# Earlier task table, earlier weight loads and one-unit turns in a routed expert stage on one core

### Which function is being tuned?

```python
logits = jnp.einsum('bsh,eh->bse', x, router_w)              # 800 tokens, H = 512, E = 8
weights, indices = jax.lax.top_k(jax.nn.softmax(logits, axis=-1), 2)
weights = weights / (weights.sum(axis=-1, keepdims=True) + 1e-06)
h13 = jnp.einsum('bsh,ehi->bsei', x, w13)                     # I = 1024
gate, up = jnp.split(h13, 2, axis=-1)
y = jnp.einsum('bsei,eih->bseh', jax.nn.silu(gate) * up, w2)
y_sel = jnp.take_along_axis(y, indices[..., None], axis=2)
out = (y_sel * weights[..., None]).sum(axis=2)                # times tanh(g), added to x
```

### Which lines change?

- VectorE makes the entries of the task table before it waits for the token columns of task 0, and reads the table back before it makes the routing weights. TensorE does the two small matmuls of the table ahead of the first `gate_up`, not behind it.
- SyncE's weight loads for task 1 wait for the list of task 1, not for the gather of its rows.
- The first unit has its own order of `silu`, `split_hi` and `split_lo` on ScalarE and VectorE.
- An odd unit gathers and turns one unit of rows and weights, not two. Its two scatter-adds stay.
- GpSimd reads the next list at the end of a turn, not at the start of the next; its drain stays in the turns of pairs and is gone from those of odd units.

```diff
@@ SyncE
-            sp.wait_ge(S["gathered"], 32)
+            sp.wait_ge(S["list_in"], 16)
@@ TensorE
-            def make_table():
-                pe.wait_ge(S["tabs_made"], 10)
-                ...
+            pe.wait_ge(S["tabs_made"], 10)
+            pe.matmul(scp[0:1, 64:64 + TILES], ones[0:E, 0:1], tabs[:, 5, :], start=True, stop=True)
+            pe.matmul(scp[0:1, 128:128 + TILES], e_col[:], tabs[:, 6, :], start=True, stop=True).then_inc(S["table_done"], 1)
...
+            def turn_x(t, k, step=1):
+                pe.wait_ge(S[f"gathered{k}"], 16 * t)
...
-                turn_x(t + 1, 0)
+                turn_x(t + 1, 0, 1 if pair_next else 2)
                 down(t, 1)
-                pe.wait_ge(S["hl_done"], 8 * t + 14)
-                turn_x(t + 1, 1)
+                if pair_next:
+                    pe.wait_ge(S["hl_done"], 8 * t + 14)
+                    turn_x(t + 1, 1)
@@ ScalarE, odd units
-                x_hi(t + 1)
+                x_hi(t + 1, 0, 2)
@@ ScalarE, task 0
+            def first_single():
+                silu(0, 0)
+                split_hi(1, 0, 0)
+                silu(0, 1)
+                split_hi(1, 1, 0)
+                silu(0, 2)
+                h_hi(0, 0)
+                h_hi(0, 1)
+                split_hi(1, 2, 0)
+                silu(0, 3)
+                h_hi(0, 2)
+                h_hi(0, 3)
+                x_hi(1, 0)
+                split_hi(1, 3, 0)
+                x_hi(1, 1)
+                for unit in range(4, 9):
+                    split_hi(1, unit, 0)
+                y_out(0, 0, 4, 2)
+                split_hi(1, 9, 0)
@@ VectorE
-            make_tabs()
+            read_table()
             make_weights()
-            read_table()
...
             def first_single():
-                split_lo(0, 4)
-                split_lo(0, 5)
+                for unit in (4, 5, 6, 7):
+                    split_lo(0, unit)
                 h_mul(0, 0)
-                split_lo(0, 6)
-                split_lo(0, 7)
+                split_lo(0, 8)
                 h_mul(0, 1)
-                split_lo(0, 8)
+                split_lo(0, 9)
                 h_mul(0, 2)
                 h_lo(0, 0)
                 h_lo(0, 1)
-                split_lo(0, 9)
+                split_lo(1, 0)
                 h_mul(0, 3)
+                split_lo(1, 1)
...
@@ GpSimd
-            with pool.Fori(1, tasks_end) as t:
-                entries_stay(t)
-                read_list(row_of(t + 1))
+            entries_stay(1, 2)
+            read_list(row_of(2))
+
+            def task(t, units):
                 hold(S["xg_turned"], 2 * t + 2)
-                gather(t + 1)
-                gather_weights()
+                gather(t + 1, units)
+                gather_weights(units)
                 add_rows(t)
                 entries_pass(t)
-                pool.drain()
+                entries_stay(t + 1, units)
+                read_list(row_of(t + 2))
+                if units == 2:
+                    pool.drain()
+
+            with pool.Fori(1, pairs_end) as t:
+                task(t, 2)
+            with pool.Fori(pairs_end, tasks_end) as t:
+                task(t, 1)
```

More of the change, by code:

```diff
@@ L50, in gated_block @@
     assert NQ * 2 * QW * 4 <= 8192 and 4 * D == P and ROWS % LP == 0 and LP <= SQ and ROWS // LP * 3 <= 2 * P and SK % 2 == 0 and HK <= 512 and NSM == O_G + 2
-    assert CAP == STEPS * U2 and 2 * T > (E + 1) * U and 2 + (2 * T // U + E) // 2 + E // 2 < TILES and U <= P and U2 <= QW
+    assert CAP == STEPS * U2 and 2 * T > (E + 1) * U and 2 + (2 * T // U + E) // 2 + E // 2 < TILES - 1 and U <= P and U2 <= QW
     mask = mask.bitcast(U8).rearrange("(p n) -> p n", p=P)
@@ L209, in gated_block @@
         w_hi w_lo gu_done silu_done h_done ht_done hh_done hl_done y_half y_done y_ready
-        list_in first_in weight_in gathered yw_free ent_kept ent_copied y_added last_added xg_turned xh_done xl_done""".split()
+        list_in first_in weight_in0 weight_in1 gathered0 gathered1 yw_free ent_kept ent_copied y_added last_added xg_turned xh_done xl_done""".split()
         S.update({n: sem(n) for n in names2})
@@ L466, in _ @@
             pick_rows(NB - 1, range(HC)).then_inc(S["rows_picked"], 1)
-            def make_table():
-                pe.wait_ge(S["tabs_made"], 10)
[L470 to L475, removed]
+            pe.wait_ge(S["tabs_made"], 10)
[3 more added lines that the diff above has]
+                pe.wait_ge(S[f"gathered{k}"], 16 * t)
                 for c in range(HC):
                     mm = pe.transpose((scp, kvp)[k][:, c * U:(c + 1) * U], xg_k[k][:, c * P:(c + 1) * P], ident[0:U, 0:U])
-                mm.then_inc(S["xg_turned"], 1)
+                mm.then_inc(S["xg_turned"], step)
             def gate_up(t, q):
@@ L517, in down, with single @@
                     mm.then_inc(S["y_done"], 2)
-            def single(t, aside=None):
+            def single(t, pair_next):
                 gate_up(t, 0)
-                if aside is not None:
-                    aside()
                 gate_up(t, 1)
@@ L581, in _ @@
             pe.sem_inc(S["xg_turned"], 2)
-            single(0, make_table)
+            single(0, True)
             pairs_end, tasks_end = task_ends(pe)
@@ L586, in _ @@
             with pe.Fori(pairs_end, tasks_end) as t:
-                single(t)
+                single(t, False)
         @block.scalar
@@ L708, in first_x_hi, with x_hi @@
                 act.activation(xTh[:, :, 0:U], rows0.rearrange("p (c s) -> p c s", c=HC)[:, :, 0:U], ACT.Copy).then_inc(S["xh_done"], 2)
[L710 to L714, removed]
+            def x_hi(t, k, step=1):
+                act.wait_ge(S["xg_turned"], 2 * t + k + 1)
+                act.activation(xTh[:, :, k * U:(k + 1) * U], (scp, kvp)[k][:, 0:HC * U].rearrange("p (c s) -> p c s", c=HC), ACT.Copy
+                               ).then_inc(S["xh_done"], step)
             def silu(t, q):
@@ L785, in pair @@
                     split_hi(t + 1, unit, t)
-                x_hi(t + 1)
+                x_hi(t + 1, 0)
+                x_hi(t + 1, 1)
                 split_hi(t + 1, 2 * NQ, t)
@@ L796, in _ @@
             act.wait_ge(S["xn2_put"], 16 * NB)
-            single(0)
+            first_single()
             pairs_end, tasks_end = task_ends(act)
@@ L1018, in _ @@
                                      ).then_inc(S["tabs_made"], 1)
+            dve.wait_ge(S["cums_made"], 5)
+            dve.tensor_scalar(tabs[:, 0, :], t_num, cums[:, 0:1], None, ALU.is_ge).then_inc(S["tabs_made"], 1)
+            dve.tensor_scalar(tabs[:, 2, :], t_num, cums[:, 4:5], nt[:, 2:3], ALU.is_equal, ALU.mult).then_inc(S["tabs_made"], 1)
+            dve.tensor_scalar(tabs[:, 3, :], t_num, float(U2), cums[:, 6:7], ALU.mult, ALU.add).then_inc(S["tabs_made"], 1)
+            dve.wait_ge(S["tabs_made"], 6)
+            dve.scalar_tensor_tensor(out=tabs[:, 1, :], in0=t_num, scalar=cums[:, 5:6], in1=tabs[:, 0, :], op0=ALU.is_lt, op1=ALU.mult
+                                     ).then_inc(S["tabs_made"], 1)
+            dve.wait_ge(S["tabs_made"], 7)
+            dve.tensor_tensor(tabs[:, 4, :], tabs[:, 3, :], tabs[:, 1, :], ALU.mult).then_inc(S["tabs_made"], 1)
+            dve.tensor_tensor(tabs[:, 6, :], tabs[:, 1, :], tabs[:, 2, :], ALU.add).then_inc(S["tabs_made"], 1)
+            dve.wait_ge(S["tabs_made"], 8)
+            dve.scalar_tensor_tensor(out=tabs[:, 5, :], in0=tabs[:, 2, :], scalar=cums[:, 7:8], in1=tabs[:, 4, :], op0=ALU.mult, op1=ALU.add
+                                     ).then_inc(S["tabs_made"], 1)
             dve.sem_inc(S["h_done"], 2 * NQ)
@@ L1025, in _ @@
             dve.sem_inc(S["yw_free"], 1)
[L1027 to L1040, removed]
             def read_table():
@@ L1047, in read_table, with x_lo @@
                 dve.sem_inc(S["tiles_ready"], 1)
[L1049 to L1054, removed]
+            def x_lo(t, k, step=1):
+                dve.wait_ge(S["xh_done"], 2 * t + k + 1)
+                cols = slice(k * U, (k + 1) * U)
+                dve.tensor_tensor(xTl[:, :, cols], (scp, kvp)[k][:, 0:HC * U].rearrange("p (c s) -> p c s", c=HC),
+                                  xTh[:, :, cols].bitcast(F32), ALU.subtract).then_inc(S["xl_done"], step)
             def h_mul(t, q):
@@ L1099, in single @@
                 h_lo(t, 3)
-                x_lo(t + 1)
+                x_lo(t + 1, 0, 2)
                 split(6, 7)
@@ L1114, in first_single @@
                 h_lo(0, 1)
-                split_lo(0, 9)
+                split_lo(1, 0)
                 h_mul(0, 3)
+                split_lo(1, 1)
                 h_lo(0, 2)
                 h_lo(0, 3)
-                split_lo(1, 0)
-                x_lo(1)
-                for unit in range(1, W_UNITS):
+                x_lo(1, 0)
+                split_lo(1, 2)
+                x_lo(1, 1)
+                for unit in range(3, W_UNITS):
                     split_lo(1, unit)
@@ L1133, in pair @@
```

(23 more changed lines are left out.)

### What did one profiled run look like?

One profiled execution on the slowest core, in us unless ns is written; L12 is line 12 of the kernel. 1 busy time (PEld: TensorE's weight loads), 2 busy tenths in 40 slices (PEclk: granted clock), 3 DMA queues, 4 the chain that ended last, 5 costly groups with the idle time before them and its releaser, 6 DMA issues.

```text
span 412.0 us, 7882 instructions
## 1 busy us (share of the span) xinstructions
PE 365.9 (89%) x2532; PEld 296.9 (72%) x2532; DVE 265.6 (64%) x495; ACT 223.6 (54%) x346; POOL 168.3 (41%) x244
## 2 busy tenths in 40 slices
PE   3879799987914999999999999999999999997982
PEld 3335355465713899799899889989979987876761
DVE  3340857876505899657557656747765756896787
ACT  1123246656506827556556456655555566795764
POOL 3630668787150360471171072053135218145173
PEclk9966699999675999999999999999999999999997
DMA  7995779822139799777677587568568667989841
GB/s 246 360 367 194 274 257 361 334 71 68 17 72 402 277 367 407 253 232 227 218 199 213 201 252 224 182 222 215 191 241 231 196 221 196 354 317 319 308 153 25
DMA packets 22075, 97.47 MB, mean 237 GB/s; under 512 B 5622, under 2 KB 6873, under 8 KB 12586
## 3 DMA queue, kind: packets, MB, share of 16 engines
q1 hardware_dynamic: 14426, 85.71, 58.6%
q0 software_dynamic: 5872, 8.27, 10.0%
q10 hardware_dynamic: 1760, 3.28, 2.4%
HBM read 90.56 MB, written 8.07 MB: 239 GB/s over the span
## 4 chain that ended last, share of the span: by engine, by line
PE 64%; DMA 9%; issue 9%; POOL 7%; DVE 6%; ACT 2%; POOLq 1%; ACTq 1%; SPq 0%; DVEq 0%
PE turnA L551 14%; PE turnB L551 14%; PE scp L565 8%; PE kvp L565 7%; DMA out_dram<-yw_b,ent 6%; PE kvp L324 5%; DVE w13l L936 2%; DMA xn<-in_x_dram 2%; DMA ent_next<-lists_d 2%; POOL ent_next L1294 2%; DVE w2l L936 2%; PE turnA L377 2%; PE turnA L362 1%; POOL out_dram L1310 1%; PE turnA L490 1%
## 5 line engine op out<-in xcount | busy, mean ns | idle before, releaser
L936 DVE TENSOR_TENSOR w13l<-stage,w13h 128x1024 fp32r<-128x1024 f32 x88 | 105.5, 1220 | 18.9 <-ACT w13h L670 18.7
L670 ACT ACTIVATE w13h<-stage 128x1024 fp32r<-128x1024 f32 x88 | 90.5, 1052 | 17.7 <-DMA stage<-in_w_dram 17.7
L936 DVE TENSOR_TENSOR w2l<-stage,w2h 128x2048 fp32r<-128x2048 f32 x22 | 50.3, 2291 | 29.9 <-ACT w2h L670 29.9
L551 PE MATMUL turnA<-xTh,w13h 128*128 128x240 f32 x192 | 53.1, 277 | 0.6 <-DVE h_t L1077 0.6
L551 PE MATMUL turnB<-xTh,w13h 128*128 128x240 f32 x192 | 53.0, 276 | 0.0
L551 PE MATMUL turnB<-xTh,w13l 128*128 128x240 f32 x192 | 52.7, 274 | 0.0
L551 PE MATMUL turnA<-xTh,w13l 128*128 128x240 f32 x192 | 52.7, 274 | 0.0
L551 PE MATMUL turnA<-xTl,w13h 128*128 128x240 f32 x192 | 52.6, 274 | 0.0
L551 PE MATMUL turnB<-xTl,w13h 128*128 128x240 f32 x192 | 52.6, 274 | 0.0
L1290 POOL DMA_INDIRECT xg<-xn_d,ent_next x10 | 12.7, 1270 | 88.5 <-issue 74.5
L670 ACT ACTIVATE w2h<-stage 128x2048 fp32r<-128x2048 f32 x22 | 42.0, 1913 | 0.0
(11 more groups left out here) (233 smaller groups left out, 825.8 us busy)
## 6 DMA issues: line engine op xcount, KB each, us to landing
stage<-in_w_dram SPq DMA_DIRECT2D x66, 1024.0 KB, 6.1
ctx_t<-in_ctx_dram SPq DMA_DIRECT2D x8, 1444.0 KB, 7.8
xT_t<-in_xT_dram SPq DMA_DIRECT2D x8, 200.0 KB, 11.2
xn<-in_x_dram SPq DMA_DIRECT2D x8, 200.0 KB
xn_d<-xn ACTq DMA_DIRECT2D x8, 200.0 KB
stage<-in_wout_dram SPq DMA_DIRECT2D x1, 1024.0 KB, 13.7
out_dram<-x ACTq DMA_DIRECT2D x4, 200.0 KB
out_dram<-yw ACTq DMA_DIRECT2D x2, 200.0 KB
```

What stands on the lines that cost most here:

```text
L551: mm = pe.matmul(bank[:, part * U2:(part + 1) * U2], wp[:, q, c, cols], xp[:, c, :], start=(c == 0 and i == 0), stop=(c == HC - 1 and i == 2))
L670: act.activation(dst, src, ACT.Copy).then_inc(S["w_hi"], 1)
L936: dve.tensor_tensor(lo, raw, hi.bitcast(F32), ALU.subtract).then_inc(S["w_lo"], 1)
```

### How long did it take before?

| what | value |
|---|---|
| median of 3 runs | 415.03 us (411.61 to 418.51) |
| profiled execution, its own time | 413.62 us |
| its span | 412.0 us |
| TensorE busy | 365.9 us, 89% of the span |
| VectorE / ScalarE / GpSimd busy | 64% / 54% / 41% |
| granted TensorE clock, mean | 0.943 |
| chain that ended last | PE 64%, DMA 9%, issue 9%, POOL 7%, DVE 6% |

### What was predicted before the run?

The prediction took TensorE's gapless six pairs as fixed, so only the ends could gain: 12 us at the front, 7 at the tail, 1 for one unit's shorter work, off 415.0, giving 395 us, range 388 to 403.

### Faster or slower?

Change in run time: -3.6%.

| | before | after |
|---|---|---|
| median | 413.77 us (4 runs, 411.61 to 418.51) | 398.30 us (4 runs, 395.55 to 399.88) |
| ratio to before | | 0.9636, 95% interval 0.955 to 0.9721 |
| span of the profiled execution | 412.0 us | 397.2 us |

Timed again beside other kernels, the same changed kernel took 393.86 us where the kernel before took 412.02: 0.9596 (0.9529 to 0.9664). The change is faster by 3.6 to 4%. Each ratio is taken over the fast runs of both kernels alone, since a few executions of either kernel are some per cent longer than the rest, so it can differ a little from the quotient of the medians.

The account below looks back on a forecast made before the run.

Parts of the forecast that it names:

- The early table brings the list read forward by about 5.5 us: Front, task 0: table made ahead of the first products, there at about 103 us; GpSimd reads the list some 5.5 us earlier.
- The loads start 12 us earlier, and 2 us of idle time are left, so the front gives 12 us: Front: task 1's loads at about 109.5, first split about 114.5, TensorE idle about 2 us, not 14.29; 12 us gained.
- the strongest way to the other side: Front: early loads collide with task 1's gathers, 10.50 us scatter-adds still pace odd units; 412 us; within 2% given 0.06.
- The six pairs run on TensorE without gaps: Middle: the change leaves the pairs' matmuls alone, so time can only come from the two ends.
- Each odd turn of GpSimd loses 3.5 us, and 7 us of it count: Tail: a row gather, a weight gather and the drain go, about 3.5 us per turn, 10 over three; 7 counted.
- A cap: Tail, odd units: once GpSimd is quicker, the splits, the products and 6 MB of loads per unit bound the unit.
- the drain of odd units: Tail, GpSimd's odd turns: dropping the drain saves 0.62 us, part of the 3.5 us per turn.
- 19 us and 1 more: Whole kernel: 12 us at the front and 7 at the tail off 415.0, 1 more for one unit's shorter work.
- The 1 us for the shorter work of one unit: Odd units: shorter work of one unit, 1 us more beyond the 19 us.

### Why the time fell by 3.6 to 4%, and which terms of the forecast were off

**The main cause.** The time fell because TensorE idles less in task 0 and because GpSimd's turns in the odd units are shorter. By the traces the larger part comes from the front, 9.3 and 11.8 us in two traces of the changed kernel against 2.5 and 7.1 us at the end. Before, the weight loads of task 1 waited for a task table that was made late and for a gather of token rows; ScalarE's activations of task 0 stood in program order behind a split of those weights, and TensorE idled for 14.29 us. With the early table and loads that wait for the list alone, that idle time was 7.06 us in one trace of the changed kernel and 3.86 in another. With both steps undone and all else kept, the kernel took 0.9876 of the time before, and TensorE idled 15.33 us; with only the wait for the gather undone it took 0.9764 and idled 10.94 us. In the traces the wait is worth about 5.3 us and the table 3.7 us, each from one trace. The rest comes from odd units that gather one unit of rows: with two units gathered again the ratio was 0.9869, and the stretch from the last pair's second output copy to the end took 72.6 us instead of 61.8 to 66.4. So the timings show that both ends count (the changed kernel has 0.9636 and 0.9596, clear of both), but not which counts more: undoing either costs about the same. Odd units that gather two units and read the next list at a turn's end were slower than those of the kernel before, whose stretch took 68.9 us.

**"The early table brings the list read forward by about 5.5 us": held.** It was issued 9.1 us after the remainder of task 0's token columns began in the kernel before (111.37 − 102.29), and 3.7 us after it in the changed one (103.05 − 99.34). In the second trace of the changed kernel GpSimd's idle time before this read, 4.02 us, ended with the stores of the lists to DRAM, not with the table.

**"The loads start 12 us earlier, and 2 us of idle time are left, so the front gives 12 us": mis-sized.** Measured against that same instruction the loads came 9.1 us earlier (19.15 to 10.09 us behind it). From it to the end of the pairs the changed kernel took 9.3 us less in the first trace, 11.8 in the second, about 9.8 on average over five traces with both steps. The absolute time of the load, 109.43 us, agrees with the forecast only because this execution's attention stage was 2.95 us shorter: that is luck. Two longer landings were left out. The list read took 4.6 us to land in the first trace (3.7 to 4.9 in all six traces with the early table), where it took 2.3 us in the kernel before. And the first split of the weights began 6.64 us after the load was issued (116.07 − 109.43), where it was 4.95 us (126.39 − 121.44). Both steps now run beside other transfers: the read right behind the last stores of the attention stage, the loads beside the gathers and the routing weights.

What was named as the strongest way to the other side, loads that collide with gathers and give the front's gain back, is thus real but small. From the load's issue to the first split it took 4.91 to 7.04 us, 6.1 on average, in the five traces where the loads leave among the gathers, and 4.95 to 5.14 us in the three where they leave behind them, the kernel with only that wait put back among them: about 1 us. In the first trace the gathers landed later too: GpSimd waited 6.67 us for the routing weights, where it waited 1.87 us before. But TensorE waited for nothing more until the pairs were done.

**"The six pairs run on TensorE without gaps": nearly.** In the kernel before TensorE idled once in the first pair, 0.61 us for VectorE, and the pairs took 202.22 us; in every kernel with the new order of the first unit they took 201.32 or 201.33 us. So 0.9 us of the 9.3 lie there.

**"Each odd turn of GpSimd loses 3.5 us, and 7 us of it count": right in kind, unsteady in size.** From the last pair's second output copy to the end the kernel before took 68.94 us, the changed one 66.40 in the first trace and 61.80 in the second: 2.5 and 7.1 us less. With the next list read at the start of a turn again, as the forecast had priced the turn, it was 62.95 us in one trace, 6.0 less. Part of what the second unit's gather had cost was on TensorE itself: in the kernel before it waited 2.22 us for those rows in the second odd unit. A cap was forecast, by the splits, the products or the loads, and it is the products that showed: where GpSimd is in time, the output copies stand 17.95 us apart, and TensorE is busy for 17.95 and 17.86 us of the two stretches between them. Whether it is in time is decided narrowly. In the first trace the second odd unit's copy waited 2.69 us for GpSimd, whose weight gather took 2.83 us and whose copy of the entries took 1.99 us; in the second the same instructions took 0.98 and 0.19 us and no output copy waited for GpSimd.

**A step that was missing: where the read of the next list went.** The forecast priced the drain of odd units at its 0.62 us and passed over the move of the read to the end of a turn. In the last turn that puts a copy of entries and a read that nobody uses ahead of the last scatter-add. In the first trace the add came 4.37 us after its output copy, with the read back at the start of a turn 1.61 us, and the end of the kernel followed that add by 6.6 and 6.4 us. In the second trace of the changed kernel the add came after 1.67 us, and in the two kernels with front steps undone after 4.36 and 1.67 us. So the move costs 2.8 us in two of these four traces and nothing in the others; the timings, 0.9554 with the old order against 0.9596 and 0.9636 without, point the same way but overlap. The move also changed what a drain costs: kept in the odd units it takes 2.5 to 5.3 us there, not 0.62, and the kernel took 399.23 us beside 393.86 without it, with intervals that overlap.

**The sum.** 19 us and 1 more were forecast, 395 us; measured were 398.3 and, timed again, 393.9 us. That it came so near is in part luck. Of the 14.8 us between the first trace and that of the kernel before, the change made 11.85 at its two ends and the attention stage's spread 2.95; in the second trace it is 18.95 and 3.65 of 22.6. The 1 us for the shorter work of one unit no run isolates; TensorE's busy time behind the pairs fell from 56.18 to 54.31 us in the first trace.

### What carries over to other kernels?

When an engine idles, follow the waits back to the first load and ask which wait its issue really needs: here a load waited for a gather it had no use of, and a small table was made behind products that did not need it. Set a forecast's times against an instruction ahead of the change, not against the clock of the trace, and give a transfer that is sent earlier the landing time it will have among its new neighbours. Work for the next turn that is put at a turn's end also runs in the last turn, where here it stood ahead of the last add, and a drain behind a read waits for that read.

### What did the runs show of the hardware?

- A drain on GpSimd right behind a list read took 2.5 to 6.1 us (39 drains in six traces). But for the first of each trace, it took 0.2 to 0.4 us more than its read took to land, as 2.48 us beside 2.2 and 5.30 beside 5.0. Ahead of the read (15 drains in two traces) it took 0.62 to 0.63 us, but 2.53 us for the first of each.
- GpSimd's copies of 120 rows of 8 integers took 0.19 us, or up to 2.1 us. In the first trace of the changed kernel the long ones end with a VectorE subtraction that had started before them (368.40 against 368.36 us, and 387.88 against 387.83):

```profile
366.08 2.28 DVE L952 TENSOR_TENSOR w2l<-stage,w2h 128x2048 fp32r<-128x2048 f32 x1
```

```profile
366.41 1.99 POOL L1320 COPY ent<-ent_now 120x8 int32<-120x8 int32 x1 [7.23 <-DMA out_dram<-yw_b,ent]
```

The Trainium skill, "SBUF — State Buffer", section "Who interferes with whom", says that a VectorE instruction with two inputs in SBUF contends with a GpSimd instruction that reads SBUF. These copies, which finish 0.04 to 0.05 us after such a subtraction, agree. So do the others: in all eight traces no copy that began inside a subtraction with both inputs in SBUF ended before it. One that began 0.32 us into a subtraction of 0.66 us with an input in PSUM, the accumulator memory (`xTl<-scp,xTh`, second trace of the changed kernel, 378.30 us), took 0.19 us and ended first.
